# Reordering the last stage of a two-layer transformer kernel: one pair of token tiles ahead of the other

## The edit

Only the order changes, in two lists. On VectorE the residual of A comes ahead of the copy of Z's transposed probabilities, A's statistics ahead of Z's softmax sum, and A's rows ahead of Z's statistics. On TensorE the attention products of Z come after the last up passes of part 0, A's transposes move into the second chunk of part 0's down products, and A's up products into the third. ScalarE's and GpSimd's lists stay as they were.

```diff
             softmax_sum(A)
+            add_att1(A)
             read_last_probsT()
+            ln_begin(x3[1], ln1(A, 1), A0, A1)
             softmax_sum(Z)
-            add_att1(A)
             add_att1(Z)
-            ln_begin(x3[1], ln1(A, 1), A0, A1)
+            ln_end(x3[1], ln1(A, 1), A0, A1)
             ln_begin(x3[1], ln1(Z, 1), Z0, Z1)
-            ln_end(x3[1], ln1(A, 1), A0, A1)
+            xn4_rest(A)
             ln_end(x3[1], ln1(Z, 1), Z0, Z1)
-            xn4_rest(A)
             xn4_rest(Z)
...
             ff_up_lo(range(0, 2))
-            for k in (1, 2):
-                att1_products(k)
+            att1_products(1)
             ff_up_lo(range(2, FF1_CHUNKS))
+            att1_products(2)
             ff_down(0, 0)
-            ff_down(0, 1)
+            ff_down(0, 1, range(0, 2))
+            ln_T(part_ps[1], ln1(1, 1), *PARTS[1][1:])
+            ff_down(0, 1, range(2, TILES))
             ff_down(0, 2, range(0, 2))
-            ln_T(part_ps[1], ln1(1, 1), *PARTS[1][1:])
+            for c in range(FF1_CHUNKS):
+                ff_up(1, c)
             ff_down(0, 2, range(2, TILES))
             ln_T(part_ps[2], ln1(2, 1), *PARTS[2][1:])
-            ff_down(0, 3, range(0, 2))
-            for c in range(FF1_CHUNKS):
-                ff_up(1, c)
-            ff_down(0, 3, range(2, TILES))
+            ff_down(0, 3)
```

## The program it belongs to

```python
x = x + L0_xattn(layernorm(x), ctx)     # linear attention
x = x + L0_ffn(layernorm(x))            # 8 experts, the best two for each token
# softmax attention
w = softmax((layernorm(x) @ Wq) @ (ctx @ Wk).T / sqrt(128))
x = x + w @ (ctx @ Wv)
# feed-forward with ternary weights, 128 -> 512 -> 128
h = gelu(layernorm(x) @ ternary(W1).T + b1)
x = x + h @ ternary(W2).T + b2
```

## Baseline

| | |
|---|---|
| time, median of 3 runs | 122.26 us (122.04 to 123.11) |
| the profiled execution's own time | 121.9 us |
| its span | 120.1 us |
| TensorE matmul busy | 114.4 us (95%) |
| VectorE busy | 81.7 us (68%) |
| ScalarE busy | 59.5 us (50%) |
| GpSimd busy | 28.8 us (24%) |

### Its profile

The page is one execution under the profiler, slowest core; times in us unless marked ns, Lnnn a source line. Parts: engine busy times, 40 slices in busy tenths (PEclk is TensorE's granted clock), DMA queues, the critical chain, the costliest instruction groups (busy, mean ns, idle before and its releaser), DMA issues.

```text
span 120.1 us, 2238 instructions
## 1 busy us (share of the span) xinstructions
PE 114.4 (95%) x748; PEld 102.0 (85%) x748; DVE 81.7 (68%) x299; ACT 59.5 (50%) x119; POOL 28.8 (24%) x37
## 2 busy tenths in 40 slices
PE   6997998999999999999999999999999998999991
PEld 6987977888898898998988989889898897687990
DVE  0569795369799679486665697946556779888311
ACT  4678866846235233434331150694503176793840
POOL 1136874144290752000000030000000033405200
PEclk9999999999999999999999999999999999999999
DMA  2999300312300000000000000000000000000022
GB/s 57 344 332 384 139 8 0 127 47 93 126 0 8 0 0 0 0 3 5 0 0 0 0 0 5 0 0 0 0 5 3 0 0 0 0 0 0 5 90 85
DMA packets 3610, 5.61 MB, mean 47 GB/s; under 512 B 528, under 2 KB 1808, under 8 KB 3600
## 3 DMA queue, kind: packets, MB, share of 16 engines
q1 hardware_dynamic: 3456, 5.47, 13.4%
q10 hardware_dynamic: 144, 0.00, 0.1%
HBM read 4.95 MB, written 0.52 MB: 46 GB/s over the span
## 4 chain that ended last, share of the span: by engine, by line
PE 80%; DVE 6%; DMA 5%; ACT 3%; issue 2%; SPq 1%; DVEq 0%
PE expert_ps L1159 23%; PE gate_ps L1113 6%; PE val_ps L1116 6%; PE gate_ps L1114 6%; PE gate_ps L1116 6%; PE val_ps L1113 6%; PE val_ps L1114 6%; DMA w_raw<-w 5%; PE side L1237 3%; PE side L1101 1%; DVE ln_stats L611 1%; ACT s_exp L497 1%; PE expert_ps L1237 1%; ACT q_relu L443 1%; PE side L1089 1%
## 5 line engine op out<-in xcount | busy, mean ns | idle before, releaser
L487 ACT ACTIVATE silu_g<-gate_ps 128x512 f32<-128x512 f32 x32 | 19.0, 598 | 41.4 <-PE gate_ps L1116 41.3
L1159 PEld LDWEIGHTS expert_ps<-w_sb,gated 128*128 128x128 f32 x248 | 30.0, 192 | 1.2
L1159 PE MATMUL expert_ps<-w_sb,gated 128*128 128x128 f32 x248 | 30.1, 275 | 0.0
L791 DVE TENSOR_TENSOR gated<-val_ps,silu_g 128x512 f32<-128x512 f32 x32 | 22.0, 689 | 9.1 <-PE val_ps L1116 6.7
L310 POOL TENSOR_TENSOR ln_rstd<-ln_var,neg_half_power 128x2 f32<-128x2 f32 (+1 forms) x12 | 10.1, 842 | 65.0 <-DVE ln_var L618 60.6
L802 DVE SCALAR_TENSOR_TENSOR x<-expert_ps,route,x 128x128 f32<-128x128 f32 x54 | 15.2, 344 | 9.1 <-PE expert_ps L1159 5.5
L1113 PE MATMUL gate_ps<-xn_hi,w_lo 128*128 128x512 f32 x31 | 13.6, 438 | 0.0
L327 POOL TENSOR_TENSOR w_lo<-w_raw,w_hi 128x512 fp32r<-128x512 f32 x8 | 10.3, 1290 | 8.0 <-ACT w_hi L378 6.7
L1116 PE MATMUL val_ps<-xn_lo,w_hi 128*128 128x512 f32 x31 | 12.2, 393 | 0.0
L1116 PE MATMUL gate_ps<-xn_lo,w_hi 128*128 128x512 f32 x31 | 12.1, 392 | 0.0
L1114 PE MATMUL gate_ps<-xn_hi,w_hi 128*128 128x512 f32 x31 | 12.1, 391 | 0.0
(11 more groups left out here) (224 smaller groups left out, 189.2 us busy)
## 6 DMA issues: line engine op xcount, KB each, us to landing
w_raw<-w SPq DMA_DIRECT2D x8, 256.0 KB, 4.5
w_sb<-w SPq DMA_DIRECT2D x8, 128.0 KB, 4.3
x_in<-x SPq DMA_DIRECT2D x2, 256.0 KB, 3.4
tw_raw<-ternary_w SPq DMA_DIRECT2D x1, 512.0 KB, 6.2
small<-pack SPq DMA_DIRECT2D x1, 402.0 KB, 5.6
small<-pack SPq DMA_DIRECT2D x1, 333.0 KB, 3.5
out<-y SPq DMA_DIRECT2D x1, 256.0 KB, 2.0
out<-y SPq DMA_DIRECT2D x2, 128.0 KB, 1.7
```

Source lines behind the costliest of these rows:

```text
L487: nc.scalar.activation(silu_g[n % SG][:, :], gate_ps[n % 2][:, :], ACT.Silu).then_inc(silu_ready, 1)
L791: nc.vector.tensor_tensor(gated[n % SW][:, :], val_ps[n % 2][:, :], silu_g[n % SG][:, :], ALU.mult).then_inc(gated_ready, 1)
L1159: last = nc.tensor.matmul(expert_bank(g, t)[:, t * P:(t + 1) * P], gated[(CHUNKS_PER_EXPERT * g + c) % SW][:, t * P:(t + 1) * P], w2_sb[:, ...
```

## Measured

The edit cost 1.1% of the run time.

The changed kernel took 123.67 us (median of 6 runs, 122.75 to 125.14), the kernel before 122.15 us beside it. The ratio is 1.0114, with a 95% interval of 1.0065 to 1.0164: the change makes the kernel slower by about 1%, and whether by more or less than 1% the interval leaves open. A second measurement of the two, made later, gave 1.0105 (1.0045 to 1.0164).

The account below looks back on a forecast made before the run. TensorE was taken to set the time at the kernel's end, with VectorE ahead of it in the chain. Eight leftover downs, 0.9 us, plus 0.35 us of waits made 1.25 us: 123.5 us, range 122.7 to 124.3 us.

Parts of the forecast that it names:

- The rows come no sooner: VectorE: first pair's statistics start only about 0.2 us earlier, second pair's sums and 0.62 us residual intervene; rows at old 109.34 us.
- The copy holds up TensorE: Copy moves from 105.28 to about 106.85 us; second pair's products wait, so TensorE's downs start 0.8 us later.
- Eight down matmuls behind, 0.9 us: TensorE: first pair's transposes start as before with 12 downs done, not 20; eight left over add twice 0.45 us.
- Waits ahead of the up products, 0.35 us: Both pairs' remainders now stand right ahead of the up products that read them; estimated 0.35 us of further waits.
- The other side: Copy delays nothing that counts, rows come sooner; TensorE's 0.48 and 0.33 us waits vanish, about 121.45 us; no separate chance given.

## Afterwards

### Why the prediction was right

The prediction was 123.5 us, 1.25 us above the time before, and the measured median was 123.67 us. At full clock the loss is 1.30 us in the later measurement and about 0.76 us in the first, and 1.20 us in the traces' tail, the stretch from the first exponential of the two pairs to the end of the last addition. The mechanism and the size of the trace's loss are what the prediction got right. That it hits the median this closely is partly luck: three of the six executions behind the median ran at a lower granted clock, of which the prediction said nothing, and the medians are 1.52 us apart. On which side of 1% the result fell is luck as well, since the interval runs from 0.65 to 1.64%.

**The main cause.** TensorE takes its list in order. The new list puts the first pair's transposes behind 12 down matmuls in place of 20, but VectorE delivers that pair's normalised rows no sooner: counted from the first exponential of the two pairs, the transposes start at 6.33 us, before at 6.36 us. Everything from there to the end then took 9.56 us in place of 8.33 us. In all five kernels with the new TensorE list that stretch was 9.54 to 9.56 us, whatever VectorE did, and the end moved one for one with the rows. Against the changed kernel: with the copy of the second pair's probabilities alone put back ahead of the first pair's residual, the rows came 0.39 us sooner and the tail was 0.41 us shorter; with the second pair's softmax sum put back as well, 0.54 and 0.55 us; with VectorE's old list beside TensorE's new one, 0.30 us later and 0.30 us longer.

**The rows come no sooner: right.** The first pair's residual can't start before that pair's products, at 2.89 us in both kernels. VectorE sat idle for 1.26 us ahead of it while the copy of the second pair's probabilities, which had stood in that gap, waited behind. The Trainium skill ("TensorE: Matmul & The Clock Gate", section "Architectural detail: the array is 16× 32×32, not 1× 128×128") calls ScalarE and VectorE strict first-in, first-out queues. The trace agrees: the transposes that the copy reads ended at 104.83 us, and it started at 106.50 us, behind the residual. The prediction named the second pair's sum and residual as what else stands between. Together they ended at 108.87 us, 0.29 us after GpSimd's power of the first pair (107.88 + 0.70 = 108.58 us). The residual alone would have been free: with the copy and the sum put back ahead of the first pair's residual, VectorE was done with it and waited 0.37 us for that power.

**The copy holds up TensorE: right in size, and rightly not in the sum.** The downs were forecast 0.8 us late and were 0.72 us late (4.45 us in place of 3.73 us). With the copy alone put back the downs started 0.74 us sooner, but the end came only 0.41 us sooner: the wait ahead of the transposes grew from 0.27 to 0.62 us. Here the delay ahead of a wait was absorbed by that wait; what counted was the copy's place ahead of the statistics on VectorE.

**Eight down matmuls behind, 0.9 us: right.** They stand in the chain of waits as 0.89 us.

**Waits ahead of the up products, 0.35 us: right only as a net, by luck.** The prediction named no row for this term. With the remainders made right ahead of them, the first up pass of each pair took 0.38 and 0.39 us in the chain, in place of 0.12 us, and 0.04 us of issue each: 0.61 us of waits, well above the 0.35 us. The second pair's transposes got 0.27 us cheaper there (0.22 us in place of 0.49 us; their rows were done 0.40 us before), which the prediction did not have. That leaves 0.34 us, and 0.89 + 0.34 = 1.23 us.

**The other side: it did not come, and it was priced too high.** The prediction allowed for 121.45 us if the rows came sooner and TensorE's two waits of the kernel before, 0.48 us for GELU and 0.33 us for the rows, both vanished. Those were read from weight loads, which run ahead of the matmuls. By the starts of the matmuls TensorE lost about 0.20 and 0.29 us there, an estimate from the timeline, so about 0.5 us was the most to be had from them, not 0.81 us. In the changed kernel the same estimate gives 0.94 us for the copy and 0.43 us for the rows.

**What was missed: the clock.** In part of the executions TensorE's mean granted clock was 0.986, and these took over a microsecond longer. With the 0.76 us in which TensorE waited for the copy filled by products that nobody reads, 4 of 12 executions still had it, and so did 4 of 16 of the kernel before beside it. So it widens the measured spread and isn't shown to belong to the change.

### What to carry to other kernels

When the list of an engine that bounds the time is reordered to use something sooner, first find when its producer can deliver it: here the consumer's list needed the rows 1.23 us sooner, and VectorE's new order gave 0.04 us. Moving one operation ahead of another on an in-order engine gains nothing if the one moved ahead must wait for data in a gap that the other had filled. And test the two halves of such a change apart: here TensorE's list alone lost 1.44 us at full clock and VectorE's alone 1.68 us, where both together lost 1.30 us, so neither can be called the good half by adding up.

### What the runs showed of the hardware

The executions of one and the same kernel fall in groups by TensorE's granted clock: in one series of 16 the kernel before took 121.55 to 122.10 us at a mean of 0.998 or more (11 executions), 123.02 to 123.06 us at 0.986 (4) and 126.82 us at 0.957 (1). In the one profile that caught it, of the kernel with only VectorE's list changed, the clock stood at 0.50 (1.2 GHz) from within the stretch 106.90 to 107.80 us on and was back at 1.00 by 111.50 us; TensorE had just waited 1.24 us for a copy and had been busy 2.61 of the last 3.99 us. Yet the kernel with TensorE's new list alone waited 1.31 us in one piece and kept 0.999 or more in all of its 4 executions. The Trainium skill ("TensorE: Matmul & The Clock Gate", section "Part 1: The HAM clock gate (the "warmup" mystery)") says that the chip sets TensorE's clock by how busy it has been lately, and that the number of matmuls at the lower clock at a kernel's start varies between runs of the same kernel. That profile, in which the clock fell behind a stretch with waits, agrees with the first; the low clock that it caught lay late in the kernel and not at its start, and what decides between the groups stays open.

GpSimd's power of a 128 by 2 tile took 0.70 us, and VectorE waited for it as soon as the work that used to fill this time was moved away.
